# A pairwise bilinear tower with its order of work and its row sums written out as a table

## The diff under test

The rule in `schedule()` is taken out. In its place stands a table of 328 words that gives the order of all steps and, for each of the 128 units, who sums it. A word is a letter and numbers: F transposes two fields (half.pair), I is an item, D a duo, C clears the sums of a half, S8 is eight matrix sums, Z and R copy the sums of a half out, J, K, L and M are the dense layers, and a, v and p are the row sum of one unit by ScalarE, VectorE and GpSimd. Counted in the table, 73 units go to ScalarE, 40 to VectorE and 15 to GpSimd. PSUM banks are now counted by a number of their own; before, the four finishing steps of the last first layer took a number each without a bank. No instruction of a step is changed.

```diff
@@ -23,31 +23,30 @@
 PRODUCT_RING = 16
 ROW_RING = 12
 GATHER_RING = 16
-SUM_BATCH = 8
-SUM_LAG = 4
-REDUCE_LAG = 2
-LAST_ITEMS = 8
 RANGES = (0, 4, 8, 16, 24, 32)
 ROWS_FROM = {0: 3, 1: 3, 2: 5, 3: 6, 4: 7}
-FIRST_LANDED = 10.8
-LANDED_EVERY = 5.0
-GATHERS_END = 165.0
-BLOCKS = 0.87
-PRODUCT = 0.6
-PRODUCTS = 1.14
-SUM = 0.215
-SWITCH = 0.3
-TRANSPOSES = 0.4
-EVACUATE = 0.38
-REDUCE = {"act": 1.95, "pool": 2.8, "dve": 0.6}
-BACKLOG = {"act": 2.5, "pool": 1.5}
-DENSE_EVERY = 5
+ORDER = """
+F0.0 F0.1 F0.2 I0.0 I0.1 F0.3 I0.2 I0.3 F0.4 I0.4 C0 F0.5 I0.5 I0.6 S8 I0.7 I0.8 F0.6 S8 I0.9 F0.7 D0.0 D0.1 a0 D0.2
+a1 I0.10 I0.11 D0.3 v2 F0.8 a3 a5 I0.12 v4 S8 I0.13 F0.9 a7 D0.4 D0.5 a8 v6 I0.14 a10 I0.15 v9 F0.10 D0.6 D0.7 v13 a11
+S8 a12 I0.16 F0.11 I0.17 D0.8 I0.18 I0.19 a14 D0.9 D0.10 a15 I0.20 v16 S8 a17 a18 I0.21 a19 D0.11 F0.12 a20 I0.22
+D0.12 I0.23 a21 F0.13 D0.13 a23 a26 D0.14 v22 F0.14 D0.15 D0.16 v24 a28 a29 I0.24 S8 I0.25 F0.15 I0.26 a31 a32 a33
+I0.27 I0.28 D0.17 v25 F1.0 v27 I0.29 D0.18 S8 a35 I0.30 F1.1 I0.31 a36 v30 D0.19 D0.20 I1.0 v34 v39 S8 a37 a38 F1.2 Z0
+a40 D0.21 I1.1 F1.3 a43 D0.22 I1.2 v41 C1 a44 D0.23 a45 a46 I1.3 v42 D0.24 D0.25 a48 v47 D0.26 F1.4 S8 D0.27 a49 D0.28
+I1.4 a50 F1.5 a51 I1.5 I1.6 I1.7 F1.6 D0.29 v52 D0.30 v55 a53 a54 S8 D0.31 I1.8 a56 F1.7 I1.9 I1.10 I1.11 v58 a57 a59
+a60 F1.8 v62 D1.0 D1.1 I1.12 S8 D1.2 a61 F1.9 a63 a64 D1.3 D1.4 I1.13 v65 R0 I1.14 D1.5 a66 I1.15 a67 K0.0 v68 F1.10
+v69 v74 F1.11 D1.6 a70 v75 a71 D1.7 K0.1 a72 a73 D1.8 D1.9 v76 v77 a81 I1.16 D1.10 F1.12 p84 S8 D1.11 a82 p86 I1.17
+v78 D1.12 F1.13 v79 a83 I1.18 K0.2 a85 I1.19 I1.20 v80 F1.14 D1.13 a87 D1.14 a88 D1.15 K0.3 v90 D1.16 a89 I1.21 D1.17
+p91 a92 p94 v93 p96 a95 I1.22 D1.18 p97 L0.0 I1.23 a98 p99 a100 D1.19 D1.20 D1.21 F1.15 D1.22 v104 a101 D1.23 S8 a102
+I1.24 v105 p103 p109 a106 D1.24 a108 p112 a111 D1.25 a114 v107 v110 I1.25 S8 D1.26 D1.27 v113 p115 L0.1 a116 D1.28
+I1.26 D1.29 p117 a119 p118 M0 a120 I1.27 p121 D1.30 v122 p124 D1.31 v125 v127 S8 I1.28 a123 I1.29 I1.30 a126 R1 I1.31
+J1.0 J1.1 J1.2 S8 J1.3 Z1 K1.0 K1.1 K1.2 K1.3 L1.0 L1.1 M1
+"""
 def pair(i, j):
...
-    steps, who, held = [], [], []
-    now = {"pe": 0.0, "dve": 0.0, "act": 0.0, "pool": GATHERS_END}
-    freed, made, unit_made = [0.0] * (SLOTS + 1), [], []
...
+    names = {"F": "fields", "I": "item", "D": "duo", "C": "clear_z", "Z": "copy_z", "R": "rows_z",
+             "J": "dense_1_rows", "K": "dense_1", "L": "dense_2", "M": "dense_3"}
+    engines = {"v": "dve", "a": "act", "p": "pool"}
+    steps, who, summed = [], {}, 0
+    for word in ORDER.split():
+        at = [int(x) for x in word[1:].split(".")]
+        if word[0] == "S":
+            steps.append(("sum", summed, at[0]))
+            summed += at[0]
+        elif word[0] in engines:
+            steps.append(("reduce", at[0]))
+            who[at[0]] = engines[word[0]]
         else:
+            steps.append((names[word[0]], *at))
+    assert summed == 2 * ENTRIES and sorted(who) == list(range(2 * UNITS))
+    return steps, [who[u] for u in range(2 * UNITS)]
...
@@ -277,7 +178,7 @@
     row_at = columns_of_rows()
-    slot_at, made_at, made = {"singles": 0}, {}, 0
+    slot_at, made_at, made, used = {"singles": 0}, {}, 0, 1
     def both_at_once(s):
@@ -285,12 +186,14 @@
     for s in STEPS:
         if s[0] in ("fields", "rows_z", "dense_1_rows", "dense_2", "dense_3") or s[:2] == ("dense_1", 0):
-            slot_at[s] = len(slot_at)
+            slot_at[s] = used
+            used += 1
         elif s[:2] == ("dense_1", 1):
             slot_at[s] = slot_at["dense_1_rows", 1, s[2]]
         elif s[0] in ("item", "duo"):
             for odd in range(2):
-                slot_at[s, odd] = len(slot_at)
+                slot_at[s, odd] = used + odd
+            used += 2
             made += 1
             made_at[s, 0] = made
             made += not both_at_once(s)
```

More of the change, by code:

```diff
@@ L149, in schedule @@
 def schedule():
-    steps, who, held = [], [], []
-    now = {"pe": 0.0, "dve": 0.0, "act": 0.0, "pool": GATHERS_END}
-    freed, made, unit_made = [0.0] * (SLOTS + 1), [], []
[L160 to L204, removed]
-        else:
[L206 to L270, removed]
+    names = {"F": "fields", "I": "item", "D": "duo", "C": "clear_z", "Z": "copy_z", "R": "rows_z",
+             "J": "dense_1_rows", "K": "dense_1", "L": "dense_2", "M": "dense_3"}
```

## The program it belongs to

```python
e = jnp.stack([tbl_f[ids[:, f]] for f in range(32)], axis=1)      # 512 x 32 x 64
p, q = e[:, ids_x, :], e[:, ids_y, :]                             # pairs i < j
pw = jnp.einsum('bpi,pij->bpj', p, w)                             # w: 496 x 64 x 64
z = jnp.einsum('bpj,bpj->bp', pw, q)                              # 512 x 496
h = jnp.concatenate([z, dense_ctx], axis=1)
h = jnp.maximum(h @ W_top1 + b_top1, 0.0)                         # 512 -> 512
h = jnp.maximum(h @ W_top2 + b_top2, 0.0)                         # 512 -> 256
y = h @ W_top3
```

## Baseline

| | |
|---|---|
| median of three runs | 242.16 us |
| profiled execution, its own time | 241.72 us |
| span of that execution in the trace | 239.8 us |
| TensorE busy | 205.4 us (86%) |
| VectorE busy | 181.1 us (76%) |
| ScalarE busy | 159.3 us (66%) |
| GpSimd busy | 143.1 us (60%) |
| units summed by ScalarE / VectorE / GpSimd | 73 / 45 / 10 |

### Its profile

One profiled execution on the slowest core, in us unless ns is written; L12 is line 12 of the kernel. 1 busy time (PEld: TensorE's weight loads), 2 busy tenths in 40 slices (PEclk: granted clock), 3 DMA queues, 4 the chain that ended last, 5 costly groups with the idle time before them and its releaser, 6 DMA issues.

```text
span 239.8 us, 5389 instructions
## 1 busy us (share of the span) xinstructions
PE 205.4 (86%) x1504; PEld 133.2 (56%) x1504; DVE 181.1 (76%) x234; ACT 159.3 (66%) x1217; POOL 143.1 (60%) x193
## 2 busy tenths in 40 slices
PE   0009679699997998989899899999999999999986
PEld 0006354446755666664656557577577565755563
DVE  6002535349899999999999998899879888999210
ACT  0022000109899989999999969989989899960021
POOL 4777777777777777777777777771606457500000
PEclk9999979769999999999999999999999999999999
DMA  3899999994313311111111111110000000000000
GB/s 70 175 178 213 206 177 194 206 177 138 68 39 69 85 28 31 27 31 28 23 31 27 30 29 23 29 29 14 0 3 3 1 1 3 1 3 0 0 3 0
DMA packets 40921, 14.36 MB, mean 60 GB/s; under 512 B 37819, under 2 KB 38331, under 8 KB 40892
## 3 DMA queue, kind: packets, MB, share of 16 engines
q1 hardware_dynamic: 33916, 9.51, 21.3%
q0 software_dynamic: 4096, 4.20, 9.2%
q10 hardware_dynamic: 2880, 0.30, 1.1%
HBM read 14.00 MB, written 0.00 MB: 58 GB/s over the span
## 4 chain that ended last, share of the span: by engine, by line
PE 54%; DVE 16%; issue 12%; POOL 12%; DMA 2%; ACT 2%; DVEq 0%
PE slots L733 17%; PE slots L672 15%; POOL gathered L466 12%; PE z_ps L761 9%; DVE rows L604 5%; DVE products L581 4%; DVE row_sums L617 4%; PE slots L785 3%; PE slots L800 3%; PE slots L791 3%; PE slots L693 3%; DVE products L587 2%; ACT rows L520 2%; DMA gathered<-in_tbl,ids_sb 1%; DVE rows L611 1%
## 5 line engine op out<-in xcount | busy, mean ns | idle before, releaser
L466 POOL DMA_INDIRECT gathered<-in_tbl,ids_sb x128 | 120.9, 945 | 40.1 <-issue 35.4
L520 ACT ACTIVATE rows<-rows 128x64 f32<-128x64 f32 x584 | 139.8, 243 | 3.4 <-DVE rows L604 2.7
L520 ACT ACTIVATION_READ_ACCUMULATOR rows<-rows 128x1 f32 x584 | 110.3, 189 | 0.0
L672 PE MATMUL slots<-e_pairs,weights 64*128 64x256 f32 x448 | 66.8, 414 | 5.3 <-DVE rows L604 2.4
L733 PE MATMUL slots<-weights,e_pairs 64*128 64x256 f32 x512 | 68.8, 393 | 1.7 <-DVE products L581 0.7
L604 DVE TENSOR_TENSOR rows<-slots,gathered 128x1024 f32<-128x1024 f32 x52 | 62.5, 1216 | 2.5 <-PE slots L733 2.4
L581 DVE TENSOR_TENSOR products<-slots,e_pairs 128x1024 f32<-128x1024 f32 x43 | 51.9, 1218 | 13.6 <-PE slots L672 13.6
L733 PEld LDWEIGHTS slots<-weights,e_pairs 64*128 64x128 f32 x512 | 48.8, 188 | 15.1 <-issue 11.8
L672 PEld LDWEIGHTS slots<-e_pairs,weights 64*128 64x128 f32 x448 | 42.5, 196 | 25.6 <-issue 22.4
L587 DVE TENSOR_TENSOR products<-slots,e_pairs 128x512 f32<-128x512 f32 x42 | 26.9, 683 | 26.1 <-PE slots L672 25.9
L481 POOL TENSOR_TENSOR rows<-rows 128x256 f32<-128x256 f32 (+4 forms) x50 | 19.8, 395 | 24.5 <-DVE rows L604 20.4
(11 more groups left out here) (39 smaller groups left out, 71.9 us busy)
## 6 DMA issues: line engine op xcount, KB each, us to landing
weights<-in_L_rec_w SPq DMA_DIRECT2D x48, 128.0 KB
gathered<-in_tbl,ids_sb POOLq DMA_INDIRECT x128, 2.5
weights<-in_L_rec_w SPq DMA_DIRECT2D x10, 64.0 KB
weights<-in_L_rec_w SPq DMA_DIRECT2D x6, 96.0 KB
w_sb<-in_W_top SPq DMA_DIRECT2D x1, 512.0 KB
w_sb<-in_W_top SPq DMA_DIRECT2D x32, 2.0 KB
w_sb<-in_W_top SPq DMA_DIRECT2D x24, 4.0 KB
weights<-in_L_rec_w SPq DMA_DIRECT2D x10, 32.0 KB, 2.2
```

Of the source, the lines that this page charges most:

```text
L466: pool.indirect_dma_start(out=gathered[:, t, x % GATHER_RING, f, :], out_offset=None, in_=tables[2 * m + f], in_offset=bass.IndirectOffset ...
L520: last = nc.scalar.activation(of, of, ACT.Copy, accum_out=row_sums_of(u)[:, t, k:k + 1])
L672: return nc.tensor.matmul(slot(s, odd)[:, HALF * c:HALF * c + HALF], weights_of.rearrange("k p l -> k (p l)"), fields, start=True, stop=True)
```

## Timing with the edit

New time over old: 0.938, so faster.

The table takes 227.1 us (226.89 to 228.46, four runs) against 242.37 us (241.91 to 243.03) for the kernel before on the same chip: a ratio of 0.938, 95% interval 0.9337 to 0.9423. The profiled execution took 226.89 us with a span of 224.3 us.

The account below looks back on a forecast made before the run. The prediction took VectorE's products and row sums to bound the middle and TensorE's blocks the late part. It took 4.7 + 0.6 = 5.3 us off 242.16, forecasting 236.8 us, range 231.5 to 241.8.

Parts of the forecast that it names:

- The term for VectorE's load: Middle stretch, before F1.10 near 141 us: seven VectorE units fewer (22, not 29) at 0.68 us each save 4.7 us.
- TensorE's room: Between 60 and 140 us TensorE, idle 1.0 and 1.7 us in 20, can take up some 4 to 7 us.
- The late stage: From 180 to 200 us TensorE is the limit; VectorE units moved later fall where it has 2 us spare, costing nothing.
- The tail: After the last eight matrix sums a first-layer block covers the copy of z, saving 0.6 us; other blocks keep their lengths.
- The risk that was named: Fixed lists stop TensorE at late gathers or row buffers; eight 1 us stops give about 245 us; slower had chance 0.13.

## Looking back

### Why the prediction was wrong

The change made the kernel 15.3 us faster, 242.4 to 227.1 us; forecast were 5.3 us, as a sum of two terms: 4.7 us from seven row sums taken off VectorE before about 140 us, where it is the limit, and 0.6 us from the copy of z in the tail.

- **The main cause of the gain is the fit of three things to each other: the order of the blocks, who sums each unit, and where in the list each sum stands.** With all three from the table the kernel takes 227.1 us. With the table's row sums in the order of the rule (the kernel before) it takes 252.6 us; with the table's order and the rule's sums 243.8 us, or 244.5 us when the rule chooses them anew for that order; with the table's order and the table's engine for every unit, but the rule's places, 253.3 us. All four are slower than before, the second and third by 1% and the others by about 5%. The prediction added up VectorE's load and the tail, and put the order of all other work at nothing but a risk. That step failed.
- **What the fit buys is that TensorE is hardly held up by the other engines.** From 60 to 140 us TensorE waited 5.5 us for VectorE and 0.6 us for ScalarE in the kernel before; with the table it waited 0.6 us for VectorE and not at all for ScalarE, and it has 658 matmul records there in place of 576. In the two slowest of the mismatched lists it is above all ScalarE that is late, as it both copies the transposed fields and sums rows. With the table's engines at the rule's places up to 13.5 us of its sums stood ahead of a copy, and ScalarE made 35% of the chain that ended last, against 0% with the table. The Trainium skill says in "PSUM — Partial Sum Buffer", section "Engine vs sequencer instructions", that the queues of ScalarE, VectorE and GpSimd are strictly first in, first out. The trace agrees: in that kernel the copy at 82.96 us came right behind 13.45 us of sums, though its transposition was done at 79.2 us. This shows how such a list goes wrong, and not that the kernel before went wrong in this way: there ScalarE was only 2% of the chain and VectorE 16%.
- **The term for VectorE's load had the right mechanism and about the right size.** It priced seven sums at their recorded 677 ns, 4.7 us, for each record's full length. Three sums in a row took 1.86 us in VectorE's line of time, so each holds up the next operation for 0.59 us and seven are 4.1 us, and with seven sums moved to VectorE in the table's list the kernel took 229.7 us, 2.6 to 3.6 us more. From 60 to 140 us VectorE had in fact eight sums fewer (18 in place of 26), which at 0.59 us each are 4.7 us, and about five more pairs of products: seven more of items, which need no row sum, and two fewer of duos. This shift from duos to items is what the order itself did there, and the prediction has no term for it.
- **The opening was left out of the sum.** With the rule's order for the first 57 to 60 us and the table after that, the kernel took 230.3 us, so the opening is worth about 3.1 us, uncertain by 2.3 us. There the kernel before showed TensorE waiting for gathers and at a low clock, and the time was taken as given by the transfers. But TensorE was already busy 15.6 of the 20 us from 20 to 40 us, so what stood next in the list when a gather was late counted there too.
- **TensorE's room was read too small.** The prediction took its idle time in the middle, 1.0 and 1.7 us in 20, as all that it could take up. From 60 to 140 us its busy time rose by 8% (73.64 to 79.42 us) and its matmul records by 14% (576 to 658), so busy time had hidden about half of the room. The Trainium skill says in "Trainium Kernel Development and Optimization", section "Performance Expectations", that matmul busy time is a bad metric for the distance to the roofline, because matmuls are pipelined. These two numbers agree with it.
- **The late stage was read rightly.** TensorE bounds it: from 140 to 200 us both kernels have about as many matmul records, 457 and 452. VectorE was busy 58.4 us there with the table where it had been busy 53.2, with two row sums more (17 in place of 15), and that cost nothing visible, as the prediction had it.
- **The tail was right as far as it went.** The 0.61 us copy of z is off the chain, covered by a first-layer block of 1.06 us.
- **The risk that was named exists, but the table isn't an example of it, and the queue was another.** The prediction said that a list in fixed order can make TensorE stand still, for about 245 us, behind a gather or behind a row buffer that GpSimd frees late. The mismatched lists made engines stand still, at 243.8 to 253.3 us, but where their traces name the cause it is ScalarE's sums ahead of its field copies, or units that came late to ScalarE.

Of the 15.3 us, 3.1 us are the opening and 2.6 to 3.6 us the seven sums, each measured by putting it back alone; with the copy's 0.6 us from the trace, some 8 to 9 us remain, give or take 3. The runs show that they hang on the fit, but not how they divide further: the parts do harm without each other. No run moved items and duos alone with sums fitted to them. Whether a better rule would reach the same time without a table wasn't tried.

### What to carry to other kernels

Where several engines work through fixed lists and share a task, price a new order as a whole. Busy times and counts give only the part that load explains, here under a third; ask for each engine which of its operations another engine waits for, and what stands ahead of those in its list. An order and a sharing of work that were tuned together can each be a loss alone, so a test that adopts half of such a change can't show what the other half is worth.

### What the runs showed of the hardware

Two things were not expected. VectorE's records overlap, in the kernel before and after: a wide product of 1.22 us keeps the next one back for only 1.13 us, and a row sum of 676 ns for 0.59 us, so means of records overstate the price of an operation by about a tenth.

The second is TensorE's clock in the opening. The view by stage, from 44 to 52 us, before and after:

```profile
44.00:52.00 8.00, 6.44 (x33) 3.32 (x33) 3.27 (x3) 0.38 (x1) 5.95 (x7) 0.57 1.15 208
```

```profile
44.00:52.00 8.00, 8.00 (x68) 5.03 (x61) 5.80 (x7) 2.84 (x22) 5.89 (x7) 1.00 1.17 204
```

A granted clock of 0.57 is mostly the lower level, 1.2 GHz; ahead of it TensorE had waited for gathers at 42.0, 43.7 and 45.6 us. The table's kernel has no such waits there and runs at 2.4 GHz, with 68 matmul records against 33. The list alone doesn't settle this: with thirteen more products done in halves and the same opening, the profiled run had a wait of 1.60 us for a gather at 46.6 us, a clock of 0.79 from 44 to 52 us, and 42 records. The table's kernel has a low stretch earlier, 0.50 from 32 to 36 us, after a wait of 2.3 us for a gather; the kernel before has one there too (0.68). The mean clock of a whole run doesn't settle its time: two runs of the table have spans of 224.2 us at a mean of 0.977 and 225.6 us at 0.992. But it isn't without weight, as of thirteen runs of the kernel before the two at a mean of 1.0 were among the three fastest, at 239.5 and 239.8 us where the median was 241.5.
